# Layer 0 of a two-layer attention kernel rewritten around key-major scores

### What is the reference?

```python
sp = einsum('bchw,nc->bnhw', x, Wsp) + bsp        # 8 gates per pixel
mg = (adaptive_avg_pool2d(sigmoid(sp), 7, 7) > 0.5)
mask = mg[..., ih[:, None], iw[None, :]]          # spread back to 32x32
cw = sigmoid(relu(x.mean((2,3)) @ Wse1.T + bse1) @ Wse2.T + bse2)
xf = (x * cw).reshape(B, C, N).transpose(0, 2, 1) # N = 1024, C = 512
Q, K, V = 8 heads of 64 from xf @ Wq.T + bq, xf @ Wk.T + bk, xf @ Wv.T + bv
scores = Q @ K^T / 8
bias = (1 - mf[:, None] * mf[None, :]) * -1e9
attn = softmax(scores + bias, axis=-1) @ V        # joined: N x 512
attn = attn @ Wo.T + bo
y = layernorm(xf + attn) * gamma + beta
```

### What does the change do?

`layer0` is written anew; layer 1 is the same.

- Scores are computed with keys on the partitions, so that the probabilities can be multiplied by the values as they are: the transposes and their copies are gone.
- The maxima of the queries are found by a second, shorter product of one fp32r matmul per half tile ("search"), one pair ahead; they enter the scores as two more rows of the operand.
- Row sums are gathered over the key tiles by GpSimd (`collect`), and turned to all partitions by a product with ones.
- Projections of queries, keys and values use three fp32r products in place of one fp32 product; the split weights are made once and kept in DRAM.
- Split queries and keys go through DRAM (`qk_d`); 12 transfers from there fill the first operands of a pair, and they start when the pair before it starts.
- Output projection, residual and layer norm of a batch run spread over the steps of the next batch. The last batch has them at the end.

```diff
+        SEARCH = {1: (None, 0, 1), 2: (2, None, 3), 3: (4, 5, 6), 4: (7, 8, 9), 5: (10, 11, 12), 6: (13, 14, 15)}
...
+                def scores(mb, s, j):
...
+                    wait(pe, exp_ok, mb * 2 * S + 2 * S + 2 * s + j)
+                    own = slice(t * P, (t + 1) * P)
+                    for g in range(NH):
+                        pe.matmul(halves(ps_t, g), ka[v][j][:, own], halves(qa[v][j], g), start=True, stop=False)
+                        mm = pe.matmul(halves(ps_t, g), kb[j][0:D + 6, own], halves(qb[v][j][0:D + 6, :], g),
+                                       start=False, stop=True)
+                    mm.then_inc(t_ps, 1)
...
+                def search(it, u, i):
...
+                    if i == 0:
+                        pe.wait_ge(a_in, it * 192 + 192)
...
+                    wait(pe, max_ok, it * TILES + i)
+                    for g in range(NH):
+                        mm = pe.matmul(halves(ps_s, g), qa[v][j][:, own], halves(ka[v][j], g), start=True, stop=True)
+                    mm.then_inc(s_ps, 1)
...
+                def step(kind, mb, s):
...
+                    scores(mb, s, 0)
...
+                    extra(kind, mb, s)
+                    search_at(0)
+                    filler(kind, mb, s, 0)
+                    scores(mb, s, 1)
+                    search_at(1)
+                    if not (kind == "first" and s == 0):
+                        if s:
+                            weigh(mb, s - 1)
...
+                    search_at(2)
+                    filler(kind, mb, s, 1)
+                    if t == 0 and not (kind == "first" and s == 0):
...
+                        sums(it - 1)
...
+                def load_first_operands(b, u, masks):
+                    v = u % 2
+                    for j in range(2):
+                        own, short = slice(D * j, D * j + D), slice(D * j, D * j + HQ)
+                        both = mask_d[one(b), 2 * u + j].rearrange("o r n -> (o r) n")
+                        for dst, src in ((qa[v][j][0:D, :], qk_d[u, 0, 0, own]),
+                                         (qa[v][j][D + 4:P, :], qk_d[u, 0, 1, short]),
+                                         (qa[v][j][D:D + 2, :], both[2:4]),
+                                         (ka[v][j][0:D, :], qk_d[u, 1, 0, own]),
+                                         (ka[v][j][D + 4:P, :], qk_d[u, 1, 0, short]),
+                                         (ka[v][j][D:D + 4, :], both)):
+                            sp.dma_start(dst.bitcast(F32), src).then_inc(a_in, 16)
...
+                def exps(mb, s, j):
...
+                    act.activation(prob[SLOT[i]][:], ps_t[:], ACT.Exp).then_inc(exp_ok, 1)
...
+                def search(it, i):
+                    dve.wait_ge(s_ps, it * TILES + i + 1)
...
+                    dve.tensor_reduce(nmax[:, at:at + 1], ps_s[:], AX_X, ALU.max, negate=True).then_inc(max_ok, 1)
...
+                def collect(kind, mb, s, j):
...
+                        pool.tensor_tensor(zacc[j][:], zacc[j][:], prob[SLOT[2 * s + j]][:], ALU.add).then_inc(zacc_ok, 1)
```

More of the change, by code:

```diff
@@ L82, in layer0 @@
         wse2 = sb("wse2", [SE, C])
[L83 to L96, removed]
@@ new lines, in layer0 @@
+        y_out = [sem("y_out0"), sem("y_out1")]
+        wr_in, wh_ok, wl_ok, ws_out = sem("wr_in"), sem("wh_ok"), sem("wl_ok"), sem("ws_out")
+        dchain = sem("dchain0")
+        S = PAIRS * NT
+        UNITS = NH * CC
+        HQ = D - 4
+        QK_STARTS = {"first": {3: 2, 7: 3, 15: 4, 19: 5, 23: 6}, "full": {3: 3, 15: 4, 19: 5, 23: 6}, "last": {3: 3}}
+        QK_AT = {kind: {s + n: u * 4 + n for s, u in begin.items() for n in range(4)}
+                 for kind, begin in QK_STARTS.items()}
@@ new lines, in layer0 @@
+        V_OWN, V_NEXT = {0: 5, 1: 6, 2: 7}, {27 + m: NT + m for m in range(5)}
+        V_AT = {"first": {**V_OWN, **V_NEXT}, "full": {**V_OWN, **V_NEXT}, "last": V_OWN}
+        WO = {7 + k: k for k in range(UNITS)}
+        WO_AT = {"first": {}, "full": WO, "last": WO}
+        SLIPS = (2 * 26 + 1, 2 * 30 + 1)
+        SPATIAL_AT, SQUEEZE_AT, EXCITE_AT = 5, 7, 8
+        MEAN_AT, VAR_AT = (12, 16), (15, 20)
+        X_HIGH_AT = {"first": {13: (0, 1), 14: (2, 3)}, "full": {10 + c: (c,) for c in range(CC)}, "last": {}}
@@ new lines, in evicted, with extra_unit @@
+        def evicted(kind, s):
+            return ("v", 4) if s == 0 else main_unit(kind, s - 1)
+        def extra_unit(kind, s):
+            if kind != "last" and s == SPATIAL_AT:
+                return "sp", 0
+            if kind != "first" and s in MEAN_AT:
+                return "lm", MEAN_AT.index(s)
+            if kind != "first" and s == VAR_AT[1]:
+                return "lv", 1
+            return None
+        BANK, BEFORE = {}, {}
+        for kind in KINDS:
+            order = [unit for s in range(S) for unit in (extra_unit(kind, s), main_unit(kind, s)) if unit]
+            had = [("v", 3), ("v", 4)]
+            BANK[kind, ("v", 4)] = 1
+            for count, unit in enumerate(order):
+                bank = (count + len(order)) % 2
+                BANK[kind, unit], BEFORE[kind, unit] = bank, had[bank]
+                had[bank] = unit
@@ L199, in layer0, with wait @@
[L199 to L209, removed]
+        def wait(engine, signal, count):
+            if not (isinstance(count, int) and count <= 0):
+                engine.wait_ge(signal, count)
@@ L211, in layer0, with ahead @@
+        def ahead(kind, u):
+            return not (kind == "last" and u == PAIRS - 1)
         with nc.Block() as block:
@@ new lines, in _ @@
+                sp.wait_ge(w0_out, 8 * 16)
+                for which in range(2):
+                    load_wqk(2, which)
+                sp.wait_ge(wsl_ok, 6)
+                for part in range(2):
+                    sp.dma_start(wv_d[part], wv[:, part].bitcast(F32)).then_inc(w0_out, 16)
+                for q in range(4):
+                    store_qk(-1, q)
+                sp.wait_ge(ones_ok, 1)
+                for i in range(2):
+                    sp.wait_ge(qd_out[i], 65)
+                load_first_operands(0, 0, 64)
@@ new lines, in _ @@
+                load_second_queries(0)
+                for g in range(NH):
+                    load_second_keys(0, g)
+                for q in range(4, 8):
+                    store_qk(-1, q)
+                for s in range(S):
+                    step("first", -1, s)
+                with sp.Fori(0, B - 2) as mb:
+                    for s in range(S):
+                        step("full", mb, s)
+                for s in range(S):
+                    step("last", B - 2, s)
+                    if s == 8:
+                        sp.wait_ge(qk_ps, B * 16)
+                        for o in range(CC):
+                            sp.dma_start(TAIL_WO[o], w_out[o]).then_inc(xr_in, 16)
+                    if s == 25:
+                        for g in range(NH):
+                            sp.wait_ge(y_out[g], (B - 1) * 16)
+                            load_residual(B - 1, g)
@@ new lines, in values @@
+                def values(kind, mb, n, part):
+                    m = n % NT
+                    if part == 0 and kind == "pre" and n == 0:
+                        pe.wait_ge(wsl_ok, 6)
+                    if part == 0 and n == NT:
+                        pe.wait_ge(wv_in, mb * 32 + 64)
+                    for c in range(2 * part, 2 * part + 2):
+                        own = slice(m * P, (m + 1) * P)
+                        mm = product(ps_f[BANK[kind, ("v", n)]][:], ((xh[:, c, own], wv[:, 0, c, :]),
+                                     (xh[:, c, own], wv[:, 1, c, :]), (xl[:, c, own], wv[:, 0, c, :])), c)
+                    if part:
+                        mm.then_inc(v_ps, 1)
@@ new lines, in project @@
+                def project(kind, mb, k, part):
+                    g = k // CC
+                    if part == 0:
+                        pe.wait_ge(wo_in[k % 2], mb * 64 + 16 * (k // 2) + 16)
+                        if k == 0:
+                            pe.wait_ge(at_ok, mb * PAIRS + PAIRS)
+                    for c in range(2 * part, 2 * part + 2):
+                        mm = pe.matmul(ps_f[BANK[kind, ("wo", k)]][:], wo[k % 2][:, c, :], halves(attn[:, c, :], g),
+                                       start=c == 0, stop=c == CC - 1)
+                    if part:
+                        mm.then_inc(wo_ps, 1)
@@ new lines, in filler @@
+                def filler(kind, mb, s, part):
+                    unit = main_unit(kind, s)
+                    if unit is None:
+                        return
+                    if part == 0:
+                        free(kind, mb, unit)
+                    if unit[0] == "qk":
+                        queries_keys(kind, mb, unit[1], part)
+                    elif unit[0] == "v":
+                        values(kind, mb, unit[1], part)
+                    else:
+                        project(kind, mb, unit[1], part)
```

(203 more changed lines are left out.)

1340 lines of the change are left out of this document (733 added, 607 removed).

### Where does the old version spend its time?

One profiled execution on the slowest core, in us unless ns is written; L12 is line 12 of the kernel. 1 busy time (PEld: TensorE's weight loads), 2 busy tenths in 40 slices (PEclk: granted clock), 3 DMA queues, 4 the chain that ended last, 5 costly groups with the idle time before them and its releaser, 6 DMA issues. The chain is left out here.

```text
span 4357.8 us, 59573 instructions
## 1 busy us (share of the span) xinstructions
PE 4064.3 (93%) x18784; PEld 2508.3 (58%) x18784; DVE 2690.5 (62%) x4252; ACT 2130.0 (49%) x3559; POOL 764.6 (18%) x855
## 2 busy tenths in 40 slices
PE   6998998998998999999899899589999999999997
PEld 3665665665664664665665665345555555555554
DVE  4566556556546557456556556366776767777676
ACT  2443443543543443443453454255665756656564
POOL 0112112102101211210210310301321303123130
PEclk8999999999999999999999999699999999999999
DMA  3313212222232231321321311532635546354452
GB/s 100 74 41 87 67 48 81 55 66 71 56 74 61 66 74 42 85 67 36 92 51 53 98 46 36 163 85 75 201 105 155 162 120 198 95 177 121 142 157 90
DMA packets 193783, 400.37 MB, mean 92 GB/s; under 512 B 27495, under 2 KB 66279, under 8 KB 192219
## 3 DMA queue, kind: packets, MB, share of 16 engines
q1 hardware_dynamic: 193570, 397.54, 33.3%
HBM read 183.39 MB, written 43.12 MB: 52 GB/s over the span
## 5 line engine op out<-in xcount | busy, mean ns | idle before, releaser
L743 DVE TENSOR_REDUCE nmax<-ps_s 128x1 f32<-128x1024 f32 x512 | 623.2, 1221 | 552.5 <-PE ps_s L369 548.8
L1325 ACT ACTIVATE prob<-ps_s,nmax 128x1024 f32<-128x1024 f32 x512 | 569.1, 1112 | 505.9 <-DVE nmax L1454 501.5
L1454 DVE TENSOR_REDUCE nmax<-ps_s 128x1 f32<-128x1024 f32 x512 | 602.2, 1217 | 229.7 <-PE ps_s L1156 214.5
L576 ACT ACTIVATE prob<-ps_s,nmax 128x1024 f32<-128x1024 f32 x512 | 569.1, 1112 | 201.0 <-DVE nmax L743 196.6
L367 PE MATMUL ps_s<-k,q 128*128 128x512 f32 x1024 | 549.0, 536 | 46.8 <-DMA qk<-qk_low 45.3
L836 POOL TENSOR_TENSOR zdiag<-ident,zinv 128x128 f32<-128x128 f32 x512 | 213.8, 418 | 2013.4 <-DVE zinv L751 2013.2
L379 PEld LDWEIGHTS ps_t<-ident,prob 128*128 128x128 f32 x4096 | 477.2, 141 | 126.5 <-issue 43.0
L379 PE MATMUL ps_t<-ident,prob 128*128 128x128 f32 x4096 | 536.2, 273 | 13.4 <-ACT pt L582 12.9
L1168 PE MATMUL ps_o<-prob,vs 128*64 128x512 f32 x2048 | 500.0, 609 | 6.0 <-DVE vs L1465 5.3
L749 DVE COPY pt<-ps_t 128x512 f32<-128x512 f32 x512 | 348.9, 682 | 238.0 <-PE ps_t L379 238.0
L397 PE MATMUL ps_o<-pt,vt 128*64 128x512 f32 x2048 | 457.2, 599 | 27.0 <-ACT pt L582 25.7
(11 more groups left out here) (176 smaller groups left out, 5595.6 us busy)
## 6 DMA issues: line engine op xcount, KB each, us to landing
wm<-split_weights SPq DMA_DIRECT2D x114, 512.0 KB, 4.1
k<-qk_high SPq DMA_DIRECT2D x132, 256.0 KB, 4.5
xraw<-in_x SPq DMA_DIRECT2D x9, 2048.0 KB, 7.7
wqk<-in_w_qkv SPq DMA_DIRECT2D x34, 512.0 KB, 5.6
q<-qk_high SPq DMA_DIRECT2D x66, 256.0 KB, 4.1
q<-qk_low SPq DMA_DIRECT2D x66, 256.0 KB, 4.3
qk<-qk_high SPq DMA_DIRECT2D x66, 256.0 KB, 4.7
qk<-qk_low SPq DMA_DIRECT2D x66, 256.0 KB, 4.7
```

The source lines that it names most:

```text
L576: act.activation(prob[:, i % 2, :], ps_s[i % 2][:], ACT.Exp, bias=nmax[:, i:i + 1], accum_out=zsum[:, i:i + 1]).then_inc(exp_ok, 1)
L743: dve.tensor_reduce(nmax[:, i:i + 1], ps_s[i % 2][:], AX_X, ALU.max, negate=True).then_inc(max_ok, 1)
L1325: act.activation(prob[SLOT[i + j]][:], ps_s[j][:], ACT.Exp, bias=nmax[:, n:n + 1], accum_out=zsum[:, n:n + 1]).then_inc(exp_ok, 1)
L1454: dve.tensor_reduce(nmax[:, n:n + 1], ps_s[j][:], AX_X, ALU.max, negate=True).then_inc(max_ok, 1)
```

### How fast was the old version?

| | us |
|---|---|
| median of three runs | 4357.99 |
| the profiled execution, its own time | 4359.63 |
| its span | 4357.8 |
| PE / DVE / ACT / POOL busy | 4064.3 / 2690.5 / 2130.0 / 764.6 |
| layer 0, start to the first instruction of layer 1 on ACT | 0 to 2783.5 |

### What did the forecast say?

TensorE was taken to bound layer 0: 253 us a batch of products, 275 expected with late transfers and VectorE; with start, tail and savings layer 0 takes 2295 us, the kernel about 3860, lowered to 3840; range 3710 to 3990 us.

### Did it help?

The edit saved 2.9% of the run time.

The kernel takes 4230.28 us (median of four runs, 4226.02 to 4237.62) against 4357.42 us for the kernel before on the same chip: ratio 0.9712, 95% interval 0.9695 to 0.9728, so it is 127 us faster. It was forecast to take 3840 us. The profiled execution has a span of 4224.2 us, 134 less than the profiled one before. Layer 1 starts at 2649 us where it started at 2783.5, and takes 1574 us before and 1575 after; the whole difference lies in layer 0.

What follows compares the result with a forecast made beforehand.

Steps and rivals of the forecast that it cites:

- The dense sum: TensorE's products in layer 0, priced at its pace: 63 us a pair of heads, 253 us a batch.
- The sum above it: Layer 0: 253 us a batch plus late transfers and VectorE's crowding, given as 275 us; layer 0 2295, kernel about 3860 us.
- the four that stood ahead: Four other transfers queued ahead of a pair's twelve operand transfers, at 1.28 us of issue each.
- GpSimd's running sums "fit": Layer 0: GpSimd's 16 sums of 2.38 us are 38 us in a pair of 63 us, and fit.
- VectorE, for perhaps 12 us a batch: Layer 0: maxima, refinement and masks crowd VectorE in some steps, adding perhaps 12 us.
- Operand transfers 4 us late in every pair, 16 us a batch: Twelve transfers start with the pair before, are wanted 11 us later, and come some 4 us late.
- The ends: Layer 0's start of 90 us and tail of 60 us, with 55 us saved in the first and last batch.
- The strongest way to a slower kernel: GpSimd's, VectorE's and transfers' waits in series each half step: pair 86 us or more, kernel 4420 us; chance of slower 0.04.

### Why was the prediction wrong?

The kernel became faster, as forecast, but by 127 us and not by about 520; 4230 us lies outside the range of 3710 to 3990.

**What made it faster.** TensorE sets the pace of most of layer 0, and its work in a batch, counted from the distances between starts, fell from 306 to 253 us. The transposes (56 us) are gone, and the search for the maxima, which the new order needs, costs 31; three fp32r products instead of one fp32 product save 17 us in the projections; cheaper products for the gates and the layer norm save about 12. For the projections a run shows it: with plain fp32 products put back the kernel took 4302 us, 72 us more, over half of the gain. That the transposes' net 25 us a batch count in the same way is read from the rows and was not undone by a run.

**The dense sum was right.** The prediction priced the new order at 253 us a batch from the distances between starts. The trace after gives 252.7.

**The sum above it was not added rightly.** 253 us with 16 for late transfers and 12 for VectorE is 281 us a batch and not 275, and layer 0 at 2295 us gives a kernel of 3870 us and not 3860. With both put right the sum is about 3918 us, still inside its range. The transfers' 16 us left out the four that stood ahead: 12 issues of 1.28 us are 15 us, 4 more than the 11 us at hand, and 16 issues would have been 9 us late.

**The step that failed: that GpSimd's running sums "fit".** The prediction had 16 sums of 2.38 us in a pair of 63 us and so took them for free. Each took 2.44 us, and with each of them cut to one column, which makes the row sums wrong and leaves all else in place, the kernel took 4018 us, 212 us less. That is over half of the 390 us between forecast and measurement, and the main cause of the missing gain. It is not all: 4018 us is still above the range. The share of GpSimd's time was the wrong question. What counts is whom it stops:

- While GpSimd adds two SBUF tiles, operations of VectorE that read two SBUF tiles, and some of those that copy or scale one, do not end before GpSimd does. A division of two tiles of 1024 columns, 1.2 us when it runs alone, took 2.4 in the mean; the 24 that started during one of these sums ended 1.08 us or more after it, so they did nearly all their work when it was over. Seven mask writes on 8 partitions took 5.4 us instead of 1.4. VectorE then was late with the maxima and the evictions for which TensorE waits: between 300 and 1800 us TensorE waited for VectorE 93 us, and with one-column sums 22. With each sum cut into four pieces, which made GpSimd busier by 259 us in all, the kernel still took 54 us less. The Trainium skill, page "SBUF — State Buffer", section "Who interferes with whom", calls the pair of ports that the two engines share an exclusive lock, for which a VectorE instruction with two SBUF inputs contends with a GpSimd instruction that reads SBUF. For VectorE in a mode that uses both ports it says that whoever issues first gets the pair for the whole instruction and that "the other **fully blocks** (not throttle)". The trace agrees.
- GpSimd's own length counts where another engine queues behind it. ScalarE waited 7.5 us in one step of each batch for GpSimd's sum of squares, with an exponential behind it. With long sums that step took 17.3 us, with the sums in four pieces 19.2, with short sums 8.8.

How the 212 us divide between the two is not settled to the microsecond. Ten one-column additions in place of each sum gave back two thirds of GpSimd's occupancy and only 25 us, and TensorE's waits for VectorE stayed gone (17 us between 300 and 1800 us) while those for the exponential came back (31 us, as with the full sums, against 17 with one addition). This points to the holding as the larger part. It does not prove the share: the last third of the occupancy was not put back, and a run that took away only the holding was not made.

**"VectorE, for perhaps 12 us a batch"**: the mechanism (refinement and masks crowd it) was right and the size was not. It left out what GpSimd does to VectorE: spread over the 4.8 batches between 300 and 1800 us, TensorE's recorded waits for VectorE are about 19 us a batch, and with one-column sums about 4 (5.2 batches). All waits and slow-clock time together are 61 us in a batch where the prediction had 22 and the kernel before 31; with the sums cut to one column 35 are left.

**"Operand transfers 4 us late in every pair, 16 us a batch"**: this did not happen. An issue took 0.54 to 0.58 us in the median for queries and keys and 0.26 for mask rows, and not the 1.28 us that was taken from a single issue, and the waits of TensorE in the middle batches name no transfer of queries or keys. What came late instead were the output projection's weights: 4.8 to 5.8 us of idle time in one step of a batch (five batches between 300 and 1800 us). They stand behind those twelve transfers in SyncE's queue and land beside 3 MB of inputs. With the weights issued first the kernel took 4194 us, 36 less, and part of the wait moved to the next step.

**The ends.** The start was put at 90 us and took 121, in which ScalarE waits 13 and 18 us for stores of split queries and keys to DRAM; the tail was put at 60 and took 73.

Together: the eight batches take 2455 us where the sum had 2145, the ends 44 us more, so layer 0 takes 2649 instead of 2295 us. The rest of the 390 us is the forecast's own: it stood at 3840 where its parts give 3870. Against the kernel before, the batches and the tail save 182 us, and the later start costs 47 of them.

**The other side.** The strongest way to a slower kernel was all waits in series in each half step, at 86 us a pair. The second and third pair of a batch did come to this length, with 91 and 85 us, though by waits in a few single steps and not in every one; the first and fourth, with 70 and 67, carry the gain.

### What carries over to other kernels?

Before giving an engine work because it is idle, ask which other engine's instructions it stops while it works, and which in-order queue stands behind it; GpSimd's share of busy time, 42% here, told neither. A sum of dense matmul time from the distances between starts was right to 1 us a batch; the error inside a batch was all in the waits, and most of it sat in five or six of 32 steps, so the steps of a batch should be listed one by one. Where holding is suspected, cut the holder into shorter instructions and keep the computation: here four pieces made the kernel 54 us faster. Shortening the held side instead (divisions, the reciprocal's refinement and the mask writes on one column, with wrong results) gained as much, 54 us, but it takes away only that work's own length: seven such writes still took 5.1 us beside two full sums.

### What did the runs show of the hardware that was not expected?

- An operation of VectorE that is held waits until GpSimd's instruction is over and then does its own work, whatever its size. Beside full sums the divisions of 128x1024 elements that were held ended 1.08 to 1.09 us after the sum. Cut to 128x1 elements, a division still had a mean of 1657 ns over three batches.
- The seven writes of a mask row are not alike. The four of 5 rows of 32 (160 elements) took 296 to 308 ns in all 96 cases and were never held; the three of 4 rows of 32 (128 elements) took 203 to 2401 ns. In the run that wrote one column of each row, the writes of five elements were held as well, up to 2349 ns. The Trainium skill, page "VectorE: DVE Perf Modes", section "Mode 2×_2P — use both read ports for one tensor", asks that the outermost dimension be "even (or odd and equal for src and dst)" for the mode that uses both ports. The trace agrees: the writes of 4 rows are the faster ones per element and the ones that are held. For the 160 elements the recorded instruction has 5 rows in its source and one run of 160 in its destination, which are not equal; for the five single elements both have 5.
- In the second and third pair of the batch from 712 to 1025 us the granted clock has a mean of 0.94 (1.00 in the others). From 797.7 to 804.5 us, for example, it is 0.50, that is 1.2 GHz; TensorE had then idled since about 795 us for the late weights. Eight products that weigh the values took 3.05 us in such a stretch instead of 1.94.
